# Norm rows, V copies and masked K on ScalarE, affine pairs on GpSimd, and streams 20 steps apart

**Profiler page.** One profiled execution on the slowest core, in us unless ns is written; L12 is line 12 of the kernel. 1 busy time (PEld: TensorE's weight loads), 2 busy tenths in 40 slices (PEclk: granted clock), 3 DMA queues, 4 the chain that ended last, 5 costly groups with the idle time before them and its releaser, 6 DMA issues.

```text
span 3457.7 us, 85475 instructions
## 1 busy us (share of the span) xinstructions
PE 3194.3 (92%) x31138; PEld 2742.1 (79%) x31138; DVE 2244.9 (65%) x12089; ACT 1527.7 (44%) x3876; POOL 1523.0 (44%) x1872
## 2 busy tenths in 40 slices
PE   5789999999999999999999999999687999999998
PEld 4678878888887877888788788777566888888887
DVE  2577777777777777677777777776305666666664
ACT  1344444444444444444444444444232444444443
POOL 1344444444444444444444454444203555545453
PEclk7999999999999999999999999999757999999999
DMA  5000000000000000000000000000020000000000
GB/s 213 1 5 8 9 7 7 7 11 7 7 7 6 7 7 12 7 7 7 7 7 11 7 7 7 6 5 5 16 75 13 12 26 21 26 21 26 24 14 7
DMA packets 38534, 59.03 MB, mean 17 GB/s; under 512 B 4592, under 2 KB 36528, under 8 KB 37040
## 3 DMA queue, kind: packets, MB, share of 16 engines
q1 hardware_dynamic: 38128, 53.58, 4.7%
HBM read 44.12 MB, written 9.44 MB: 15 GB/s over the span
## 4 chain that ended last, share of the span: by engine, by line
PE 85%; ACT 7%; DVE 4%; issue 2%; POOL 1%; SPq 1%; DMA 0%; POOLq 0%; DVEq 0%; ACTq 0%
PE B L771 14%; PE B L829 12%; PE B L872 11%; PE B L883 10%; PE B L805 7%; PE B L841 7%; PE B L778 6%; PE B L862 4%; PE B L761 4%; PE B L849 3%; ACT score L1003 2%; PE B L964 2%; ACT xT L986 1%; PE B L855 1%; ACT w_sb L1036 1%
## 5 line engine op out<-in xcount | busy, mean ns | idle before, releaser
L696 POOL TENSOR_TENSOR score<-score,nmax 128x512 f32<-128x512 f32 (+1 forms) x1024 | 1009.1, 1001 | 738.5 <-DVE nmax L1151 737.5
L1003 ACT ACTIVATE score<-B 128x512 f32<-128x512 f32 (+1 forms) x1024 | 561.9, 572 | 571.9 <-PE B L829 569.7
L829 PE MATMUL B<-const_sb,score 128*128 128x128 f32 x3840 | 579.1, 280 | 57.8 <-POOL score L696 27.7
L690 POOL TENSOR_TENSOR rstd<-var,half 128x1 f32<-128x1 f32 x448 | 254.9, 570 | 844.6 <-DVE var L1242 844.0
L829 PEld LDWEIGHTS B<-const_sb,score 128*128 128x128 f32 x3840 | 451.9, 144 | 130.1 <-issue 41.7
L872 PE MATMUL B<-xT,w_sb 128*128 128x128 f32 x3328 | 438.3, 279 | 10.5 <-ACT xT L986 8.8
L771 PE MATMUL B<-xT,w_sb 128*128 128x128 f32 x3072 | 422.4, 285 | 24.7 <-ACT xT L986 14.0
L986 ACT ACTIVATE xT<-B,cols_sb 128x128 f32<-128x128 f32 x768 | 308.1, 459 | 291.4 <-PE B L761 289.0
L1151 DVE CUSTOM_DVE_ANT_0 score<-B,const_sb 128x128 f32<-128x128 f32 x1792 | 402.1, 285 | 49.0 <-PE B L805 28.0
L771 PEld LDWEIGHTS B<-xT,w_sb 128*128 128x128 f32 x3072 | 381.3, 196 | 60.2 <-issue 37.3
L872 PEld LDWEIGHTS B<-xT,w_sb 128*128 128x128 f32 x3328 | 405.1, 193 | 28.5 <-issue 13.2
(11 more groups left out here) (135 smaller groups left out, 4302.4 us busy)
## 6 DMA issues: line engine op xcount, KB each, us to landing
cs<-in_ctx_in_dram SPq DMA_DIRECT2D x64, 128.0 KB, 2.7
w_sb<-in_w_in_dram SPq DMA_DIRECT2D x1, 7168.0 KB, 22.8
w_sb<-in_w_in_dram SPq DMA_DIRECT2D x1, 4224.0 KB, 12.7
x<-in_x_dram SPq DMA_DIRECT2D x32, 128.0 KB, 2.1
x<-cn SPq DMA_DIRECT2D x32, 128.0 KB, 2.0
x<-x SPq DMA_DIRECT2D x32, 128.0 KB, 2.1
e<-mod SPq DMA_DIRECT2D x32, 128.0 KB, 3.4
out_dram<-cn SPq DMA_DIRECT2D x32, 128.0 KB, 2.0
```

What stands on the lines that cost most here:

```text
L696: pool.tensor_tensor(sc, sc, b["nmax"][:, s.g, 0:n].unsqueeze(2).to_broadcast([P, n, S]), ALU.subtract).then_inc(sub_ready[j], 1)
L829: mm = pe.transpose(out[:, h * S:(h + 1) * S], b["score"][:, s.g, h, :], ident)
L1003: act.activation(b["score"][:, s.g, 0:wide, :].rearrange("p h t -> p (h t)"), src[:, 0:wide * S], ACT.Exp, scale=-1.0).then_inc(free, 1)
```

**Old kernel.**

| what | value |
|---|---|
| median of three runs | 3457.85 us |
| the profiled execution | 3459.49 us, span 3457.7 us, mean granted clock 0.96 |
| TensorE matmul busy | 3194.3 us (92%) |
| VectorE busy | 2244.9 us (65%) |
| ScalarE busy | 1527.7 us (44%) |
| GpSimd busy | 1523.0 us (44%) |
| norm rows on VectorE (L1248), four groups | 175.1 + 29.2 + 16.0 + 13.7 us, 448 passes |
| affine pairs on VectorE (L1189, L1191) | 43.0 + 47.3 us, 96 + 96 passes |
| V copies on VectorE (L1120) | 106.0 us, 256 passes |
| masked K of L0 on VectorE (L1090) | 51.1 us, 128 passes |

**Task.**

```python
# L0 (EPS = 1e-5)
def _layernorm(x, g, b):
    m = jnp.mean(x, axis=-1, keepdims=True)
    v = jnp.mean((x - m) ** 2, axis=-1, keepdims=True)
    return (x - m) / jnp.sqrt(v + EPS) * g + b
Q = jnp.einsum('bsd,hdk->bhsk', x, Wq) * m
K = jnp.einsum('bsd,hdk->bhsk', kv, Wk) * m
V = jnp.einsum('bsd,hdk->bhsk', kv, Wv) * m
energy = jnp.einsum('bhsk,bhtk->bhst', Q, K)
score = jax.nn.softmax(energy / jnp.sqrt(jnp.asarray(dk, energy.dtype)), axis=-1)
out = jnp.einsum('bhst,bhtk->bhsk', score, V) * m
...
# L1: norm, attention, residual; norm, feed-forward, residual (encoder, then decoder with cross attention)
x = x + _mha(_ln(x, enc_n1_s, enc_n1_b), _ln(x, enc_n1_s, enc_n1_b), enc_in_w, enc_in_b, enc_out_w, enc_out_b, eb)
h = _ln(x, enc_n2_s, enc_n2_b)
x = x + (jax.nn.relu(h @ enc_ff1_w.T + enc_ff1_b) @ enc_ff2_w.T + enc_ff2_b)
...
# L2: the recurrence between the two phases of the kernel
def step(s, u_t):
    s = jax.nn.silu(s @ A.T) + u_t
    return (s, s)
```

**Modification.** The rows of a norm are written by ScalarE as `src * rstd + shift`, where `shift = -mean * rstd` is a new one-column product on GpSimd. The affine pair after a norm (multiply, add) goes from VectorE to GpSimd. The V copy goes from VectorE to ScalarE in five of eight attentions, and the two masked copies of K in L0's two attentions go from VectorE, which read them from SBUF, to ScalarE, which reads PSUM. In phase 1 the streams stand 20 steps apart instead of about 40. All order strings and the bank tables of both phases are new; the work and the steps' order within a stream stay as they were.

```diff
@@ the stagger; the order strings of all engines and the bank table are replaced too @@
-LEAD = {1: (0, 42, 81, 120), 2: (0, 22, 31, 44)}
+LEAD = {1: (0, 20, 40, 60), 2: (0, 22, 31, 44)}
...
@@ -153,8 +153,6 @@
 
     if kind == "Q":
         return {"q0": 1} if o.get("lenmask") else {}
-    if kind == "KX":
-        return {"km": 1} if o.get("lenmask") else {}
     if kind == "LEN":
         return {"dve": 2, "len": 1}
     if kind == "M":
@@ -164,9 +162,9 @@
     if kind in ("O", "X6"):
         return {"res": 1}
     if kind == "LN":
-        return {"dve": 2, "var": 1, "rstd": 1, "rows": 1}
+        return {"dve": 2, "var": 1, "rstd": 2, "rows": 1}
     if kind == "AFF":
-        return {"dve": 2}
+        return {"aff": 2}
     if kind == "F2":
         return {"res": 1} if o["m"] == o["M"] - 1 else {}
     if kind == "MASK0":
@@ -178,7 +176,7 @@
     return {}
 
 
-NAMES = ("km", "res", "q0", "len", "sub", "dve", "var", "rstd", "rows")
+NAMES = ("res", "q0", "len", "sub", "dve", "var", "rstd", "rows", "aff")
 WRITES = {"T": "dst", "AT": "xT", "Q": "QT", "K": "KM", "V": "V", "VA": "oT", "OT": "att"}
 
 
@@ -204,18 +202,22 @@
     if engine == "pe":
         return [] if s.kind in ("MASK0", "RES", "CTXM", "LN", "AFF", "KX", "M", "KEEP1") else [""]
     if engine == "act":
+        if s.kind == "LN":
+            return ["norm"]
         mine = (s.kind in ("T", "AT", "F1", "U", "MOD1", "KEEP2", "TR") or s.kind == "K" and s.lenmask
-                or s.kind == "Q" and not s.keep or s.kind == "VA")
+                or s.kind == "Q" and not s.keep or s.kind == "VA" or s.kind == "V" and s.on_act)
         return [""] if mine else []
     if engine == "pool":
-        return ["rstd"] if s.kind == "LN" else ["residual"] if s.kind in ("O", "X6") or last else ["sub"] if s.kind == "M" else []
+        return [""] if s.kind == "AFF" else ["rstd"] if s.kind == "LN" else ["residual"] if s.kind in ("O", "X6") or last else ["sub"] if s.kind == "M" else []
     if s.kind == "LN":
-        return ["stats", "norm"]
+        return ["stats"]
     if s.kind in ("O", "X6") or last:
         return ["sum"]
     if s.kind == "Q":
         return [""] if s.keep or s.lenmask else []
-    return [] if s.kind in ("T", "K", "SC", "SL", "TR", "VA", "AT", "F1", "F2", "U", "MOD1", "KEEP2") else [""]
+    if s.kind == "V" and s.on_act or s.kind == "KX" and s.lenmask:
+        return []
+    return [] if s.kind in ("AFF", "T", "K", "SC", "SL", "TR", "VA", "AT", "F1", "F2", "U", "MOD1", "KEEP2") else [""]
 
 
 class Phase:
@@ -239,6 +241,8 @@
                     last[s.dst if kind == "T" else WRITES[kind]] = s.begin
                 if "res" in signals(kind, o):
                     last["sum"] = s.begin
+                elif kind == "AFF":
+                    last["sum"] = s
                 elif "dve" in signals(kind, o):
                     last["sum"] = None
                 steps.append(s)
@@ -331,13 +335,13 @@
 def qkv(q, k, v, ksrc="xT", scale=None, qb=None, kb=None, keep=False, load=None, lenmask=False, then=[]):
     o = dict(heads=16, keep=keep, load=load, lenmask=lenmask)
     return [("K", dict(o, w=k, src=ksrc, b=kb))] + then + [("Q", dict(o, w=q, src="xT", b=qb, scale=scale)),
-            ("KX", dict(o, b=kb)), ("V", dict(o, w=v, src=ksrc, restore=load == "w0" or keep))] + ([("LEN", dict(first=load == "w0"))] if lenmask else [])
+            ("KX", dict(o, b=kb)), ("V", dict(o, w=v, src=ksrc, restore=load == "w0" or keep, on_act=not (load == "w0" or keep)))] + ([("LEN", dict(first=load == "w0"))] if lenmask else [])
 
 
 def early_kv(k, v, kb, heads, load=None):
 
     o = dict(heads=heads, src="cT", load=load)
-    return {"TR2": [("K", dict(o, w=k, b=kb)), ("KX", dict(heads=heads, b=kb))]}, [("V", dict(o, w=v))]
+    return {"TR2": [("K", dict(o, w=k, b=kb)), ("KX", dict(heads=heads, b=kb))]}, [("V", dict(o, w=v, on_act=heads == 16))]
 
 
 def out_proj(w, b, res, dst, ahead=[]):
@@ -474,6 +478,7 @@
             b["mv"] = sb(f"mv_{j}", [P, 2])
             b["var"] = sb(f"var_{j}", [P, 1])
             b["rstd"] = sb(f"rstd_{j}", [P, 1])
+            b["shift"] = sb(f"shift_{j}", [P, 1])
             b["amax"] = sb(f"amax_{j}", [P, 1])
             b["m0"] = sb(f"m0_{j}", [P, 1])
             b["m1"] = sb(f"m1_{j}", [P, 1])
@@ -487,12 +492,12 @@
 
         full = [sem(f"full_{n}") for n in range(BANKS)]
         drained = [sem(f"drained_{n}") for n in range(BANKS)]
-        km_ready = per_stream(sem, "km_ready")
         len_ready = per_stream(sem, "len_ready")
         sub_ready = per_stream(sem, "sub_ready")
         res_ready = per_stream(sem, "res_ready")
         q0_ready = per_stream(sem, "q0_ready")
         dve_wrote = per_stream(sem, "dve_wrote")
+        aff_wrote = per_stream(sem, "aff_wrote")
         var_ready = per_stream(sem, "var_ready")
         rstd_ready = per_stream(sem, "rstd_ready")
         rows_ready = per_stream(sem, "rows_ready")
@@ -558,7 +563,10 @@
 
         def wrote(ph, s, it):
 
-            if s.before.get("sum"):
+            made = s.before.get("sum")
+            if made and made.kind == "AFF":
+                return aff_wrote[s.j], ph.value(made, "aff", it, 2)
+            if made:
                 n, k = ph.done(s.before["sum"], it)
                 return drained[n], k
             return dve_wrote[s.j], ph.value(s, "dve", it)
@@ -687,7 +695,19 @@
                 if s.kind == "LN":
 
                     pool.wait_ge(var_ready[j], ph.value(s, "var", it, 1))
+                    if ph.value(s, "rows", it):
+                        pool.wait_ge(rows_ready[j], ph.value(s, "rows", it))
                     pool.tensor_tensor(b["rstd"][:, :], b["var"][:, :], half[:, :], ALU.pow).then_inc(rstd_ready[j], 1)
+                    pool.wait_ge(rstd_ready[j], ph.value(s, "rstd", it, 1))
+                    pool.tensor_scalar(b["shift"][:, :], b["mv"][:, 0:1], b["rstd"][:, :], -1.0, ALU.mult, ALU.mult).then_inc(rstd_ready[j], 1)
+                elif s.kind == "AFF":
+
+                    if it == 0:
+                        pool.wait_ge(loaded["rows1"], DMA)
+                    pool.wait_ge(rows_ready[j], ph.value(s, "rows", it))
+                    pool.tensor_tensor(b["x"][:, :], b["xn"][:, :], row(s.affine[0]), ALU.mult).then_inc(aff_wrote[j], 1)
+                    pool.wait_ge(aff_wrote[j], ph.value(s, "aff", it, 1))
+                    pool.tensor_tensor(b["x"][:, :], b["x"][:, :], row(s.affine[1]), ALU.add).then_inc(aff_wrote[j], 1)
                 elif s.kind == "M":
                     n = s.heads // GROUPS
                     sc = b["score"][:, s.g, 0:n, :]
@@ -792,10 +812,7 @@
                     fill(pe.matmul(out[:, 0:16], ones_bf[:, :], b["lenok"], start=True, stop=True), ph, s, it)
                 elif s.kind == "SC":
 
-                    if s.lenmask:
-                        pe.wait_ge(km_ready[j], ph.value(s, "km", it))
-                    else:
-                        copied(ph, s, it, "KM")
+                    copied(ph, s, it, "KM")
                     copied(ph, s, it, "QT")
                     outs = [take(ph, s, it, r) for r in range(GROUPS)]
                     per_strip = s.heads // 8
@@ -978,6 +995,11 @@
 
             def run(ph, s, part, it):
                 j, b = s.j, buf[s.j]
+                if s.kind == "LN":
+                    act.wait_ge(rstd_ready[j], ph.value(s, "rstd", it, 2))
+                    act.activation(b[s.dst][:, :], b[s.src][:, :], ACT.Identity, bias=b["shift"][:, :],
+                                   scale=b["rstd"][:, :]).then_inc(rows_ready[j], 1)
+                    return
                 src, free = filled(ph, s, it)
                 if s.kind == "T":
                     if s.gb:
@@ -996,7 +1018,14 @@
                         a = act.activation(b["QT"][:, :, :].rearrange("p c s -> p (c s)"), src[:, 0:D], ACT.Copy)
                     a.then_inc(free, 1)
                 elif s.kind == "K":
-                    act.activation(b["KT"].rearrange("p c s -> p (c s)"), src[:, 0:D], ACT.Copy).then_inc(free, 1)
+                    act.activation(b["KT"].rearrange("p c s -> p (c s)"), src[:, 0:D], ACT.Copy)
+                    for n in range(2):
+                        a = act.activation(b["KM"][:, :, n, :], src[:, 0:D].rearrange("p (c s) -> p c s", c=C), ACT.Copy,
+                                           scale=const_of("parity")[:, n:n + 1])
+                    a.then_inc(free, 1)
+                elif s.kind == "V":
+                    act.activation(heads_of(b, 16)[:, :, 0:D // 16], src[:, 0:D].rearrange("p (h d) -> p h d", h=16),
+                                   ACT.Copy).then_inc(free, 1)
                 elif s.kind == "TR":
 
                     wide = s.heads // GROUPS
@@ -1084,12 +1113,6 @@
 
                     parity = const_of("parity")
                     made = s.before["KM"]
-                    if s.lenmask:
-                        after_own(ph, made, it)
-                        for n in range(2):
```

(64 more changed lines are left out.)

**After the run.** Run time went down by 6.1%.

| | before | after |
|---|---|---|
| median | 3457.09 us (3451.34 to 3459.59, 4 runs) | 3246.24 us (3242.90 to 3247.66, 4 runs) |
| ratio | | 0.9391, 95% interval 0.9375 to 0.9407 |
| profiled span | 3457.7 us | 3244.4 us |

The account below looks back on a forecast made before the run. TensorE was taken to bound the kernel, busy for 659.4 of 700 us in the middle of the first phase. The terms gave 3458 - 60 - 35 = 3363 us, predicted as 3365 us, range 3305 to 3435.

Parts of the forecast that it names:

- VectorE less crowded, about half of the idle time remains: 60 us: First phase, 173 to 2400 us: of 129 us idle TensorE time about half stays once VectorE is relieved, saving 60 us.
- Counting the moved work by its sum: About 442 us leave VectorE: norm rows 234, affine pairs 90, V copies 67, masked K 51; helpers then near 52% each.
- None of this is work of TensorE, so only its idle time can shrink: First phase: the moved passes are not TensorE's, so only its idle share, 5.8% in the middle, can shrink.
- 35 us from both ends: Start and end of the first phase: streams 20 steps apart instead of 42 run alone half as long, saving 35 us.
- The second phase gives nothing: Second phase: it loses next to nothing now, so no saving was expected there.
- GpSimd's added work: On GpSimd: 192 passes at 738 ns add 142 us, and 448 new one-column products some 100 more.
- The feared side, a longer norm: First phase: norm crosses more engines, subtractions queue, streams collide; TensorE idle 9%, about 3500 us; chance of slower 0.10.

**Why the prediction was wrong in size and in mechanism.**

**The direction was right, the sum came to 95 us where 211 were measured.** The gain has three parts: 120 us in the seven middle rounds of phase 1, 74 us at its ends (84 in the drain, less 10 at the start) and 19 us in phase 2. The main cause of the largest part is a pair, not one change. A middle round took 295.8 us before. With all work back on VectorE but the new stagger, TensorE order and PSUM bank table it took 295.7; with the work moved but the old stagger, order and table, 295.2; with both, 278.7. Neither half alone gives 1 us a round. In whole times the first half alone is 3384.8 us (72 gained, at the ends and in phase 2), the second 3465.1 (nothing gained), and both together, with the orders of the three helper engines made anew as in the two halves, 3266.9. The helper orders that came with the change bring it to 3246.2.

**"VectorE less crowded, about half of the idle time remains: 60 us" failed.** The step took TensorE's idle time for VectorE's doing. In 1200 us of the middle of the kernel before, TensorE waited 65.2 us, 52.0 of it for ScalarE and 8.1 for VectorE. The 28.4 us for norm rows, which the prediction called the dearest wait, lie elsewhere: 22.6 of them come after 2350 us, and 1.2 in those 1200. Under the old TensorE order, VectorE's load fell from 213.7 to 175.0 us a round and the idle time only from 16.8 to 16.5. Of the 64.4 us of waits left, at least 33.8 are by the kernel's code for a PSUM bank that TensorE's own order wants again before ScalarE has emptied it. With the new order and bank table there are fewer waits for ScalarE, but VectorE's results are wanted sooner than a full VectorE has them: with everything back on VectorE, TensorE waited 24.9 us for VectorE and 39.4 for ScalarE, and was idle for 18.6 us a round; with everything moved it waited 2.0 and 11.2 us, and was idle for 5.5. That the two were tied was not in the prediction, which gave the new orders no term at all.

**Counting the moved work by its sum was wrong too.** This was tried by putting pieces back on VectorE under the new stagger and TensorE order, with helper orders made anew in each kernel, against 3266.9 us with nothing put back. The norm rows were 234 of the 442 us of passes that left VectorE, and putting them back alone cost 5.8 us in the whole kernel (3272.7). The affine pairs, 90 us, cost 72.8 when they followed them (3345.4), and V copies with masked K, about 117 us, cost 46.2 alone (3313.1). A reason for the norm rows that the rows bear out, though no run isolates it: on ScalarE a row pass takes 600 ns after a new GpSimd product of 273 ns; on VectorE it took 547 and needed no product. Their path became longer while VectorE's queue became shorter. In 1200 us TensorE waited 5.6 us for rows made on ScalarE, and no wait for rows put back on VectorE is on the list. Why the affine pair weighs so much per microsecond is open. When it followed the norm rows back, TensorE's waits for VectorE in 1200 us rose from 8.6 to 24.3 us, the largest (9.0) for masked rows of the context and not for the pair's result, so a queue in front of other work is likely; it was not tried apart.

**"None of this is work of TensorE, so only its idle time can shrink" failed.** In five rounds with the same 14161 matmuls its busy time fell from 1395.7 to 1365.6 us. By the five rounds a round lost 17.3 us, of which 11.2 had been idle and 6.0 had been counted as busy. A likely reading is that busy time of pipelined matmuls holds part of their stalls. The weight loads of the same rounds kept their time (1198.9 and 1197.4 us), and under the new TensorE order busy time fell with idle time: 277.4 us a round where 18.6 were idle, 277.5 at 16.0, 276.0 at 15.8, 274.9 at 11.9, 274.1 at 8.0, 274.0 at 7.0 and 273.1 at 5.5. No run isolates it.

**"35 us from both ends" was mis-sized.** The sum read 2400 to 2560 us as the end of phase 1, but the scan begins at 2509.6 and fills nearly a third of that window. The halved lead halves the drain: the last copies of the four streams were spread over 2349.3 to 2506.7 us, 157 us, and are now spread over 2239.1 to 2312.3, 73 us. The drain fell from 160.3 to 76.2 us and stood at 76.9 with the work back on VectorE, so it comes from the stagger with its order, whoever does the work. The spread, read and halved, would have given near 80 us for the drain; against it stands a later first copy (278.5 to 288.5 us, and 302.6 with the work back), as the leading stream now shares its first round sooner. Start and drain together hold the matmuls of one more round. Less one round each (438.8 - 295.8 and 364.7 - 278.7), the ends lost 143 us before and 86 after, and 84 with the work back on VectorE: what the stagger with its order gave the ends themselves is 57 to 59 us.

**"The second phase gives nothing" was wrong by 19 us.** It read the full busy share there as a floor. With the work back on VectorE and the new order phase 2 took 839.1 us, with the moved work and the old order 862.6, before 856.5: this part comes from the new TensorE order and banks of phase 2, whose stagger did not change.

**What held, and where luck helped.** VectorE's passes fell by 429 us in sum (2725.9 to 2297.0) where 442 were forecast; its busy time fell by 358, as passes overlap in the record. GpSimd's added work was forecast at 242 us and its busy time rose by 233 (1523.0 to 1756.2). That is closer than its terms: the new products took 122 us, not 100, and the affine pairs 141, while its other passes became some 24 us shorter. ScalarE's was forecast at 283. Its passes rose by 389 in sum (1625.4 to 2014.4) and its busy time by 315 (1527.7 to 1843.0), since a norm pass takes 600 ns and not the 384 of a plain copy; no wait of TensorE for ScalarE came to more than 14.8 us in the whole kernel. The feared side, a longer norm, did not come: TensorE's wait for norm rows fell from 28.4 to 14.8 us. A fuller GpSimd does show: the wait for its subtractions rose from 27.7 to 36.4 us and is now the dearest.

Open: the stagger, the TensorE order and the bank table were not separated. The helper orders that came with the change are worth 20.7 us over those made anew, so each difference between kernels with orders made anew may be off by about as much, and no kernel tells what such orders cost under the old TensorE order.

**What to carry to other kernels.**

Where every engine runs a fixed order, look at which engine ends the bottleneck's waits before moving work off a helper. Here moving the work alone gave less than 1 us a round, the bottleneck's new order, stagger and bank table alone gave less than 1 as well, and both gave 17. Judge moved work by putting each piece back, not by its sum: the largest piece was worth 6 us, one of less than half its size 73. Read the drain of staggered streams from the spread of their last results, and count what the start gives back. Treat busy time of pipelined matmuls as an upper bound of their work, not as a floor.

**What the runs showed of the hardware.**

A ScalarE pass over 128x256 took 384 to 387 ns as a plain copy, 476 ns with one per-row factor read from memory (the masked K) and 600 ns with a per-row factor and a per-row bias (the norm rows). The Trainium skill, in ScalarE: Activation LUTs ("What ACT_TABLE_LOAD costs"), gives 186 ns plus 0.833 ns a column for a pass with constant scale and bias, and about 93 ns more for each such operand, which gives estimates of about 399, 492 and 585 ns; the trace agrees within 4%.

TensorE's granted clock in the first 173 us was 0.76, 0.64, 0.84 and 0.96 in four windows of some 43 us before, and 0.80, 0.88, 1.00 and 1.00 after; in the second of them the engine was busy for 33.7 us instead of 28.1, in the third for 38.3 instead of 30.2. In the scan it is at 0.50, the 1.2 GHz level, in both (2560 to 2600 us before, 2350 to 2400 after), and the scan's 91.6 us did not move.

Two passes of VectorE that the change leaves alone became slower: the length mask from 380 to 610 ns in the mean and its short companion from 228 to 394, 64 of each. The amount of GpSimd's work does not decide it: the mask took 309 ns with the work moved under the old stagger, and 601 with norm rows and affine pairs back on VectorE and GpSimd's load as before. What GpSimd does at that moment fits. From 600 to 1200 us, in four of the kernels, the mask took 290 ns where no GpSimd pass over 128x256 or more was under way at its start. Where one was, or began within 0.05 us of it, the mask did not end until about 0.1 us after that pass, which made it up to 1150 ns long. A GpSimd pass that began 0.08 or 0.09 us after it did not lengthen it, and neither did GpSimd's one-column passes.
